# Cross-attention kernel: the turn of the maxima one unit earlier in odd steps, and the next step's first scores spread over the last three units

## The diff under test

Two constants. `PAUSE[par][1]` is the number of units left free between the last maximum and the turn; for odd steps it goes from 1 to 0, and the turn moves from unit 22 to unit 21. In odd steps PE takes the turn ahead of the unit's products. `HOLD[1]` says how long PE holds back the next step's first three groups of scores in an odd step: with 2 all three stood behind the products of unit 26; with 0 they stand behind the products of units 24, 25 and 26, one each. Even steps keep their order.

```diff
@@ -668,9 +668,9 @@
     GUESS_AT = 4
     LAST = STEPS - 1
     AHEAD = 3
-    HOLD = (0, 2)
+    HOLD = (0, 0)
     TURN_BY = LAST - 4
-    PAUSE = ((0, 1), (1, 1))
+    PAUSE = ((0, 1), (1, 0))
     LEAD = (1, -1)
```

## The program it belongs to

```python
q = ln @ Wq                                        # 16 heads of 64
kv = jnp.concatenate([xn, ln], axis=-2) @ Wkv      # 1601 context rows and 64 latents
k, v = jnp.split(kv, 2, axis=-1)
q, k, v = heads(q), heads(k), heads(v)
logits = jnp.einsum('bhld,bhsd->bhls', q * scale, k * scale)
w = jax.nn.softmax(logits.astype(jnp.float32), axis=-1).astype(logits.dtype)
out = jnp.einsum('bhls,bhsd->bhld', w, v)
return out.transpose(0, 2, 1, 3).reshape(B, L, INNER) @ Wo
...
x = x + _L0_xattn_ref(ctx_1024, _layernorm(x, axis=-1), ...)
...
x = x + _L1_xattn_ref(ctx_1024, _layernorm(x, axis=-1), mask_BxS2_bk0, ...)
```

## Baseline

| | us |
|---|---|
| median of 3 | 2011.71 (2007.66 to 2015.58) |
| the profiled execution: its own time | 2016.63 |
| its span from first to last instruction | 2014.9 |
| PE busy | 1900.2 (94%) |
| DVE busy | 1646.1 (82%) |
| ACT busy | 1266.2 (63%) |
| POOL busy | 921.5 (46%) |
| mean granted TensorE clock | 0.972 of full speed |

### One profiled run, no edit

The page is one execution under the profiler, slowest core; times in us unless marked ns, Lnnn a source line. Parts: engine busy times, 40 slices in busy tenths (PEclk is TensorE's granted clock), DMA queues, the critical chain, the costliest instruction groups (busy, mean ns, idle before and its releaser), DMA issues. The chain is left out here.

```text
span 2014.9 us, 34833 instructions
## 1 busy us (share of the span) xinstructions
PE 1900.2 (94%) x12250; PEld 1028.9 (51%) x12250; DVE 1646.1 (82%) x3926; ACT 1266.2 (63%) x2267; POOL 921.5 (46%) x1016
## 2 busy tenths in 40 slices
PE   7899999999999999898888999999999999998786
PEld 6444545445454545433756445454545454545584
DVE  7789899888989896599686887979797878886657
ACT  4466667676767667444234887777777777776312
POOL 5576666676667652198432533323232323232004
PEclk9899999999999999989998999999999999999898
DMA  5223222222222120132203021112111111110000
GB/s 164 70 69 89 77 80 69 69 69 69 82 69 69 53 69 2 48 118 91 83 11 82 14 48 40 39 39 61 40 39 40 43 37 44 35 31 20 12 1 11
DMA packets 148711, 110.53 MB, mean 55 GB/s; under 512 B 120876, under 2 KB 136216, under 8 KB 148408
## 3 DMA queue, kind: packets, MB, share of 16 engines
q1 hardware_dynamic: 148536, 108.31, 19.5%
HBM read 65.15 MB, written 14.29 MB: 39 GB/s over the span
## 5 line engine op out<-in xcount | busy, mean ns | idle before, releaser
L1334 DVE TENSOR_TENSOR x_p_lo<-x_psum,x_p_hi 128x512 f16<-128x512 f32 (+1 forms) x864 | 581.2, 682 | 106.5 <-ACT x_psum L1086 106.4
L1085 ACT ACTIVATE x_p_hi<-x_psum 128x512 f16<-128x512 f32 (+1 forms) x448 | 268.1, 599 | 254.2 <-PE x_psum L925 207.0
L1085 ACT ACTIVATE x_p_hi<-x_psum,x_bcol 128x512 f16<-128x512 f32 (+1 forms) x416 | 289.1, 695 | 141.2 <-PE x_psum L925 138.2
L951 PE MATMUL x_psum<-x_p_hi,x_x_both 128*128 128x512 f16 (+1 forms) x832 | 317.4, 381 | 6.5 <-DVE x_p_lo L1334 5.6
L923 PE MATMUL x_psum<-x_q,x_xT_both 128*128 128x512 f16 x832 | 316.9, 381 | 6.7 <-DMA x_q<-x_shift_rows 6.7
L924 PE MATMUL x_psum<-x_q,x_xT_both 128*128 128x512 f16 x832 | 316.3, 380 | 0.0
L925 PE MATMUL x_psum<-x_q,x_xT_both 128*128 128x512 f16 x832 | 316.3, 380 | 0.0
L952 PE MATMUL x_psum<-x_p_lo,x_x_both 128*128 128x512 f16 (+1 forms) x832 | 315.9, 380 | 0.0
L953 PE MATMUL x_psum<-x_p_hi,x_x_both 128*128 128x512 f16 (+1 forms) x832 | 315.8, 380 | 0.0
L1273 DVE CUSTOM_DVE_ANT_0 x_junk<-x_psum,x_brow 128x512 bf16<-128x512 f32 (+2 forms) x512 | 279.3, 584 | 6.5 <-PE x_psum L1002 6.3
L1276 DVE TENSOR_REDUCE x_mx<-x_psum 128x1 f32<-128x512 f32 (+2 forms) x512 | 276.4, 583 | 3.3 <-PE x_psum L1002 2.9
(11 more groups left out here) (506 smaller groups left out, 3588.0 us busy)
## 6 DMA issues: line engine op xcount, KB each, us to landing
x_x_both<-context_rows SPq DMA_DIRECT2D x32, 832.0 KB, 5.1
context_rows<-x_x SPq DMA_DIRECT2D x16, 832.0 KB, 3.4
x_raw<-in_ctx SPq DMA_DIRECT2D x16, 768.0 KB
ssm_c_row<-ssm_bc_rows SPq DMA_DIRECT2D x16, 512.0 KB, 4.6
ssm_b_wide<-ssm_bc_rows SPq DMA_DIRECT2D x7, 512.0 KB, 3.6
x_mrow<-in_mask_BxS_bk SPq DMA_DIRECT2D x16, 200.1 KB
x_xT_both<-context_rows SPq DMA_TRANSPOSE x96, 3.9
moe_W<-in_L_ffn_eW SPq DMA_DIRECT2D x3, 512.0 KB, 5.6
```

Source lines behind the costliest of these rows:

```text
L951: pe.matmul(out, v_hi, p_hi[r][rows, :], start=start, stop=False)
L1085: act.activation(p_hi[r][rows, :], score[r][rows, :], ACT.Exp, scale=SCORE_UNIT, **bias).then_inc(p_hi_ready, 1)
L1334: v.tensor_tensor(p_lo[r][rows, :], score[r][rows, :], p_hi[r][rows, :], ALU.subtract).then_inc(p_lo_ready, 1)
```

## Measured

The kernel now needs 0.95% more time.

The changed kernel takes 2030.72 us (median of 4, 2029.57 to 2031.54), the kernel before 2012.24 us (4 runs in the same comparison): ratio 1.0095, 95% interval 1.0076 to 1.0115. It is slower by 15 to 23 us.

What follows compares the result with a forecast made beforehand. TensorE was taken to bound the kernel around the change, VectorE close behind in units with maxima. 14 x (1.03 + 0.65) = 23.5 us, less some 3 us for small waits: 2012 + 20 = 2032 us, range 2019 to 2040.

Steps and rivals of the forecast that it cites:

- The turn waits for the reduce: At the turn after odd steps, one unit earlier: TensorE idles 1.03 us until VectorE's final reduce of the maxima ends.
- The first products wait for the copy: At the next step's first products: two score groups (1.3 us) before VectorE's copy and subtraction chain; 0.87 us idle, 0.75 more.
- What gated these products before: Before the change, at the next step's first products: VectorE's 2.17 us copy and subtraction chain, 2.6 us covered, 0.12 us idle.
- The DMA of the shift row is not late: At the next step's first scores: distance from the DMA's issue stays about 2.8 us with both moves, so no wait.
- What small waits give back: Over the 14 boundaries: some 3 us off the 23.5 us sum, for small waits that the idle time absorbs.
- The way to the other side: At boundaries: exponentials start about 1 us sooner, winning up to 1 us each, 1998 us; faster by over 0.5%: 0.08.

## Looking back

### Why the prediction was right, and where its terms were off

The forecast was 2032 us with 80% on slower; measured are 2031 us, 0.95% more (0.76 to 1.15%). Below, a boundary is the passage from an odd step to the even step behind it, 14 in all, read from the start of unit 24's first score matmul to the even step's first product. These 14 stretches grew by 18.1 us together, which is the measured difference (18.5 us).

The main cause: at each boundary the change lets TensorE, the engine that bounds the kernel there, arrive too early at two instructions whose operands VectorE has not made yet, and TensorE stands still. Its waits for the reduced maxima (at the turn) went from none to 13.7 us, those of the products for the low halves from 5.6 to 11.6 us (0.59 us at each of the 14 boundaries, as the profile prints them), at equal busy time (1900.2 and 1899.5 us).

- **The turn waits for the reduce: right.** The forecast took 1.03 us for it from the distance between the place where TensorE would arrive and the end of VectorE's last reduce. Measured were 1.06 us in the first and 1.22 us in the second attention. With the early turn alone the kernel took 1.0053 of the time before (1.0036 to 1.0069), and each boundary 0.78 us more. With the turn put behind the three products of its unit, the wait fell to 0.41 us (second attention 0.57) and the time from 1.0095 to 1.0059.
- **The first products wait for the copy: right for the changed kernel.** Forecast was 0.87 us of idle time, 0.75 us more than before (0.65 in the sum), since two groups of scores instead of four cover the copy (1.23 us) and the subtraction. Measured were 0.75 us, which is 0.62 us more than before in the first attention and 0.43 in the second (0.76 against 0.33). The chain from the start of the scores behind unit 26 to the first products was put at 2.17 us; it took 2.06 us (262.98 to 265.04). With the copy moved behind the subtraction this idle time was gone at all boundaries and the time fell from 1.0095 to 1.0047.
- **What gated these products before: wrong.** The forecast let the same chain leave 0.12 us idle before the change, which its own sizes do not give: 2.6 us of scores cover 2.17 us in full. The subtraction then waited for ScalarE's exponential, which ended at 262.21, while the copy had ended at 261.67. The early scores brought the exponentials forward and made the copy the gate. In the second attention that idle time had been longer, 0.33 us against 0.13, so this wait grew by less there.
- **The DMA of the shift row is not late: right, and only because of the early turn.** The forecast kept 2.8 us between issue and first scores; measured are 2.65 us (257.54 to 260.19), where 2.04 us are needed. With the early scores alone the first scores were 0.74 us late on the DMA, and the kernel took 1.0080 of the time before (1.0064 to 1.0097), about as much as with both moves. So the early turn did send the shift row 0.6 us earlier (3.28 us instead of 3.88 us behind the start of unit 24's scores), but it paid for that at its own wait about what the DMA's lateness would have cost. The Trainium skill, page "SBUF — State Buffer", section "The DMA setup-cost knee", puts a DMA's fixed cost at roughly 2 us whatever its size; the 2.04 us of this 8 KB transfer agree.
- **What small waits give back: too small.** The forecast saw no later idle time that would give back the turn's wait, yet took 3 us off the sum for small waits. The waits by themselves are 7 x 1.06 + 7 x 1.22 = 16.0 us at the turn and 7 x 0.62 + 7 x 0.43 = 7.4 us at the products, 23.3 in all; the 14 stretches grew by 18.1, so 5.2 us came back. Most of it (3.4 us) is right behind the turn: before, 0.27 us (255.54 to 255.81; second attention 0.43) lay between the turn's start and the next products', which had to wait for the subtraction, and now 0.11 us.
- **Part of the agreement is luck.** The two waits were forecast at 23.5 us together and measured 23.3, but only because 1.6 us too little at the turn (14.4 for 16.0) and 1.7 us too much at the products (9.1 for 7.4) cancel. The 2 us too little that was taken off for small waits is what is left between the forecast of 20 us more and the 18.1 to 18.5 us measured.
- **The way to the other side did not open.** ScalarE did start the next step's exponentials early (261.75, 3.3 us ahead of the first products that need them, 1.9 us before the change), but in the changed kernel TensorE was not short of them: with the copy out of the way the first products followed the scores without any gap, and the kernel was still slower than before by 0.3 to 0.6%.

### What to carry to other kernels

On the engine that bounds the kernel, an instruction in an in-order queue should stand only where its operand is already made: read the end of the producer and the place's arrival time from the timeline, and the difference is about what each move costs, times the number of places, less what later small waits give back (here 5.2 of 23.3 us). Work that seems to be held back too long (three groups of scores behind the last products) may be the cover for a chain on another engine (here a copy and a subtraction, 2.06 us up to the first products). Before spreading it out, see what it covers and which engine ends last there; the gate can change with the move, as it did here from ScalarE to the copy. Two moves that feed each other (an earlier transfer, an earlier consumer) have to be measured one by one and together: here one alone cost 10.9 us, the other 17.9, and both 18.1.

No kernel with both repairs was run (the copy behind the subtraction, and the turn behind its unit's products). If their savings in the stretches add, 10.5 and 8.6 us of the 18.1, it would be an estimated 1 us under the kernel before, which these comparisons could not tell from equal.

### What the runs showed of the hardware

The landing time of the small DMA (8 KB, issued by SyncE) was only bounded by 2.8 us before. Where TensorE waited for it, with the early scores alone, the first scores started 2.04 us after the issue (262.32 to 264.36), and 2.01 to 2.04 us after it at all 14 boundaries; with the turn behind the products, where the row arrived just in time, it was 2.01 to 2.03 us. Stops of TensorE of 0.75 to 1.22 us, 28 times in 2 ms, did not move the mean granted clock (0.972 before and after).
